# Attention stacks for the next head quads: rounded by ScalarE, subtracted by GpSimd, and made in the turns without scores

### Which function is being tuned?

```
x = x + 0.5 * ffn(layernorm(x))           # two layers of local attention and a gated MLP
x = x + attn(layernorm(x))                # the change acts here
x = x + 0.5 * ffn(layernorm(x))

def attn(x):                              # x (4, 1024, 128), 16 heads of 8
    q, k, v = split_heads(binlinear(x, Wq, bq)), ..., ...   # weights: sign * mean |w|
    att = softmax(einsum('bhtd,bhsd->bhts', q, k) * 8 ** -0.5)
    return binlinear(merge(einsum('bhts,bhsd->bhtd', att, v)), Wp, bp)
```

### Which lines change?

The chunks get a list of turns of their own: the first two are made before turn 0, the other ten in turns 0, 1, 3 to 6 and 11 to 14, which have no score units in the new plan. ScalarE now writes two results of a chunk: the biased value (`whole`, two buffers) and its rounded part. GpSimd subtracts the one from the other, and copies the queries of a quad right after them; VectorE has no part in chunks. TensorE may use a chunk's bank again when ScalarE has read it. GpSimd's selection of `XQ` moves behind the chunks. Scores of a job may start three turns after its last maximum instead of four, and the first value product of a job is put at least two turns behind the last product of the job before instead of one.

```diff
-ROWS_WAIT = 4
-
-CHUNK_AHEAD = (8, 7, 6, 5)
+ROWS_WAIT = 3
+
+CHUNKS_EARLY, CHUNK_SLOTS = 2, (0, 1, 3, 4, 5, 6, 11, 12, 13, 14)
...
-                        at = max(n + 1 + i * step, at + (first + i == 0))
+                        at = max(n + 1 + i * step, at + (2 if first + i == 0 else 0))
...
-        for j in range(1, QUADS):
-            first = next(n for n, slot in enumerate(self.slots) if slot.maximum and self.jobs[slot.maximum[1]].quad == j)
-            for ahead, chunk in zip(CHUNK_AHEAD, CHUNKS_OF):
-                self.slots[first - ahead].chunk = ("chunk", j, *chunk)
+        self.chunks = [("chunk", j, *chunk) for j in range(1, QUADS) for chunk in CHUNKS_OF]
+        for n, chunk in zip(CHUNK_SLOTS, self.chunks[CHUNKS_EARLY:], strict=True):
+            self.slots[n].chunk = chunk
...
+        whole = sb("whole", [P, 2, 512])
...
-                        pe.wait_ge(chunk_freed, len(CHUNKS_OF) * j)
+                        pe.wait_ge(chunk_kept, len(CHUNKS_OF) * j)
...
-                        pe.wait_ge(chunk_freed, plan.chunks.index(before) + 1)
+                        pe.wait_ge(chunk_high, plan.chunks.index(before) + 1)
...
             values(6, 8).then_inc(v_filled, 1)
+            for use in plan.chunks[:CHUNKS_EARLY]:
+                chunk(use)
...
                 if n >= 2:
-                    act.wait_ge(chunk_freed, n - 1)
+                    act.wait_ge(chunk_kept, n - 1)
+                at = i * QUADS + j
+                nc.scalar.activation(whole[:, n % 2, 0:stop - start], e_bank(use)[:, 0:stop - start], ACT.Identity,
+                                     bias=m.row_bias[:, at:at + 1]).then_inc(chunk_whole, 1)
                 nc.scalar.activation(low_high[:, n % 2, 0:stop - start], e_bank(use)[:, 0:stop - start], ACT.Identity,
-                                     scale=m.low[:, i:i + 1], bias=low_bias[:, i * QUADS + j:i * QUADS + j + 1]).then_inc(chunk_high, 1)
+                                     scale=m.low[:, i:i + 1], bias=low_bias[:, at:at + 1]).then_inc(chunk_high, 1)
...
+            for use in plan.chunks[:CHUNKS_EARLY]:
+                take_chunk(use)
...
-                if chunk:
-                    keep_chunk(chunk)
-                chunk = slot.chunk
...
-            pool.wait_ge(chosen, 1)
+            pool.wait_ge(q_clear, QUADS)
+            pool.wait_ge(blocks_s, 2)
+            pool.wait_ge(blocks_v, 2)
+            for n, (_, j, i, start, stop) in enumerate(plan.chunks):
+                pool.wait_ge(chunk_high, n + 1)
+                if n:
+                    pool.wait_ge(chunk_kept, n)
+                nc.gpsimd.tensor_tensor((k_stack[j] if i else queries)[:, start:stop], whole[:, n % 2, 0:stop - start],
+                                        low_high[:, n % 2, 0:stop - start].bitcast(FP32), ALU.subtract).then_inc(chunk_kept, 1)
+                if not i and stop == TQ:
+                    pool.wait_ge(chunk_kept, n + 1)
+                    for h in range(4):
+                        if j > 1 or h:
+                            pool.wait_ge(blocks_p, 4 * (j - 1) + h)
+                        nc.gpsimd.tensor_copy(q_stack[j][block_rows(h), h % 2, :],
+                                              queries[block_rows(h), :].bitcast(FP32)).then_inc(blocks_p, 1)
+                    pool.wait_ge(blocks_p, 4 * j)
```

More of the change, by code:

```diff
@@ L1336, in __init__ @@
         self.number = {use: k for k, use in enumerate(order)}
-        self.chunks = [slot.chunk for slot in self.slots if slot.chunk]
-        self.banked = []
+        self.banked = self.chunks[:CHUNKS_EARLY]
         for slot in self.slots:
@@ L1427, in attention_phase @@
                          cen_banks=(4,), var_banks=(5,))
-        (ring_filled, ring_freed, half_filled, chunk_filled, chunk_high, chunk_freed, high_ready, blocks_v, blocks_s, blocks_p, e_filled, e_done, av_done,
+        (ring_filled, ring_freed, half_filled, chunk_filled, chunk_whole, chunk_high, chunk_kept, high_ready, blocks_v, blocks_s, blocks_p, e_filled, e_done, av_done,
          o_evicted, rd_ready, o_clear, split, chosen, split_x, chosen_x, ones_in, bias_low, q_clear, v_filled, v_taken) = (sem(s) for s in (
-             "ring_filled", "ring_freed", "half_filled", "chunk_filled", "chunk_high", "chunk_freed", "high_ready", "blocks_v", "blocks_s", "blocks_p", "e_filled",
+             "ring_filled", "ring_freed", "half_filled", "chunk_filled", "chunk_whole", "chunk_high", "chunk_kept", "high_ready", "blocks_v", "blocks_s", "blocks_p", "e_filled",
              "e_done", "av_done", "o_evicted", "rd_ready", "o_clear", "split", "chosen", "split_x", "chosen_x", "ones_in",
@@ L1634, in stack @@
                                                       low.bitcast(FP32), ALU.add, ALU.subtract)
[L1636 to L1646, removed]
             def keep_values(half):
@@ L1693, in _ @@
                 nc.vector.tensor_copy(q_stack[0][block_rows(h), h % 2, :], queries[block_rows(h), :].bitcast(FP32)).then_inc(blocks_v, 1)
-            chunk = None
             for n, slot in enumerate(plan.slots):
@@ L1722, in _ @@
             nc.gpsimd.tensor_tensor(XQ[:, :], chosen_part[:, 0, :], chosen_part[:, 1, :], ALU.add).then_inc(chosen_x, 1)
[L1723 to L1730, removed]
         @block.sync
```

### Where does the old version spend its time?

The page is one execution under the profiler, slowest core; times in us unless marked ns, Lnnn a source line. Parts: engine busy times, 40 slices in busy tenths (PEclk is TensorE's granted clock), DMA queues, the critical chain, the costliest instruction groups (busy, mean ns, idle before and its releaser), DMA issues. The chain is left out here.

```text
span 560.9 us, 11394 instructions; the slowest of 8 cores (551.0 to 560.9 us)
## 1 busy us (share of the span) xinstructions
PE 464.4 (83%) x4515; PEld 301.8 (54%) x4515; DVE 393.8 (70%) x531; ACT 346.8 (62%) x590; POOL 186.1 (33%) x147
## 2 busy tenths in 40 slices
PE   5489999999999887689877869888856989879875
PEld 1367777777777765344322322334534767657764
DVE  1677789889788864785775857884148788768852
ACT  4365877686687774322665746777545586576663
POOL 2156967655565400601002020000005654245400
PEclk9688999999999999855798998999888999998997
DMA  7610001000110000000000000000001100000000
GB/s 213 221 39 20 21 22 29 20 20 22 29 29 20 12 2 0 0 1 0 1 2 0 2 2 1 1 3 1 2 16 23 39 11 22 19 20 21 15 10 11
DMA packets 7108, 13.22 MB, mean 24 GB/s; under 512 B 1616, under 2 KB 2576, under 8 KB 7056
## 3 DMA queue, kind: packets, MB, share of 16 engines
q1 hardware_dynamic: 7056, 12.49, 8.6%
HBM read 5.83 MB, written 0.33 MB: 11 GB/s over the span
## 5 line engine op out<-in xcount | busy, mean ns | idle before, releaser
L1663 DVE TENSOR_REDUCE att_neg_max<-psum 128x1 f32<-128x1024 f32 x80 | 97.1, 1223 | 36.1 <-PE psum L1495 36.0
L1624 ACT ACTIVATE att_probs<-psum 128x512 f32<-128x512 f32 x160 | 87.5, 595 | 45.7 <-PE psum L1532 41.3
L1495 PE MATMUL psum<-att_k_stack,att_q_stack 64*128 64x512 f32 x160 | 67.0, 509 | 8.0 <-DVE att_neg_max L1663 5.7
L708 POOL TENSOR_TENSOR f_rot<-f_rot 128x1024 f32<-128x1024 f32 x24 | 57.0, 2376 | 34.6 <-DVE f_rot L1097 34.0
L1532 PE MATMUL psum<-att_q_stack,att_k_stack 64*128 64x512 f32 (+1 forms) x192 | 61.1, 432 | 3.5 <-DVE att_k_stack L1633 3.5
L718 POOL TENSOR_TENSOR f_rot<-f_rot,f_rnorm 128x512 f32<-128x512 f32 x48 | 51.2, 1088 | 25.8 <-ACT f_rnorm L978 24.0
L1551 PE MATMUL psum<-att_probs,vq 128*9 128x256 f32 (+1 forms) x768 | 53.2, 369 | 7.5 <-ACT att_o_sb L1602 7.4
L700 POOL TENSOR_TENSOR f_rot<-f_rot,f_inverse 128x1024 f32<-128x1024 f32 x21 | 39.8, 1897 | 39.4 <-DVE f_inverse L1128 39.4
L1495 PEld LDWEIGHTS psum<-att_k_stack,att_q_stack 64*128 64x128 f32 x160 | 28.0, 217 | 45.8 <-DVE att_neg_max L1663 24.4
L690 POOL TENSOR_TENSOR f_h_low<-xs,f_h_high 64x256 fp32r<-64x256 f32 x16 | 11.2, 701 | 106.4 <-ACT f_h_high L950 105.9
L737 PE MATMUL psum<-wqkv_high,f_h_high 128*128 128x512 f32 x68 | 32.9, 484 | 8.1 <-DVE f_rot L1097 5.3
(11 more groups left out here) (160 smaller groups left out, 1186.2 us busy)
## 6 DMA issues: line engine op xcount, KB each, us to landing
f_v_mix<-f_v_cur SPq DMA_DIRECT2D x48, 128.0 KB, 2.3
late_base<-in_rot SPq DMA_DIRECT2D x1, 1024.0 KB, 10.6
su_wqkv<-in_wqkv SPq DMA_DIRECT2D x1, 768.0 KB, 7.8
spare<-in_wqkv SPq DMA_DIRECT2D x1, 768.0 KB, 14.5
late_w<-in_w SPq DMA_DIRECT2D x1, 684.0 KB, 12.0
X<-in_x_t SPq DMA_DIRECT2D x2, 256.0 KB, 4.2
wo<-in_wo SPq DMA_DIRECT2D x1, 512.0 KB, 12.5
att_q_stack<-att_m_rows SPq DMA_DIRECT2D x32, 1.0 KB
```

The costliest lines, as they stand in the source:

```text
L708: ops.tensor_tensor(rot[n.s % 4][:, :], rot[n.s % 4][:, :], rot2[n.s % 2][:, :], ALU.add).then_inc(add_done, 1)
L1495: last = nc.tensor.matmul(ring(k)[:, kc * 512:(kc + 1) * 512], q_stack[j][half, h % 2, qt * P:(qt + 1) * P], k_stack[j][half, kc * 512:(kc ...
L1624: nc.scalar.activation(probs[:, unit.n % PROBS, :], e_bank(unit), ACT.Exp, scale=float(DH) ** -0.5).then_inc(e_done, 1)
L1663: last = nc.vector.tensor_reduce(neg_max[:, job.quad, row:row + 1], bank, AX.X, ALU.max, negate=True)
```

### How long did it take before?

| | |
|---|---|
| time, median of 3 runs | 561.24 us (560.93 to 561.99) |
| the profiled execution | 562.85 us; span of its slowest core 560.9 us |
| attention phase in that span | about 222 to 404 us |
| TensorE / VectorE / ScalarE / GpSimd busy | 83% / 70% / 62% / 33% |
| VectorE, maximum (128x1024), 80 times | 1.22 us each |
| ScalarE, exponential (128x512), 160 times | 0.60 us each |
| ScalarE, rounded part of a chunk, 12 times | 0.70 us each |
| VectorE, stack of a key / query chunk | 0.74 / 0.54 us |
| GpSimd, 128x512 product elsewhere / 32x640 copy here | 1.09 / 0.71 us |

### What was predicted before the run?

The prediction took TensorE's serial list of turns as the bound from 280 us on, with VectorE pacing the first seven turns. Gains of 9, 7.5, 5 and 1.3 us: 561.2 - 23 + 6 = 544 us, range 537 to 552.

### Did it help?

Run time went down by 3.6%.

The changed kernel takes 541.34 us (540.62 to 542.96) against 561.09 us: ratio 0.9639, 95% interval 0.9614 to 0.9665. The forecast was 544 us, range 537 to 552. The span of the profiled execution is 540.8 us on core 6, the slowest; cores 1, 3, 4, 5 and 7 end between 531.1 and 533.4 us.

What follows compares the result with a forecast made beforehand.

Steps and rivals of the forecast that it cites:

- The bank waits behind VectorE: Attention phase: with a chunk's bank freed by ScalarE's rounding, nearly all of TensorE's waits for it go, 9 us counted.
- The projections leave the full turns: Third and fourth quads: eight chunks leave the full turns, four key chunks and four query chunks, saving TensorE 7.5 us.
- The later first product: Output evictions: ten waits cost TensorE 7.4 us; with the first product a turn later, 5 us of gain counted.
- Scores a turn earlier: Attention phase: one scoreless turn fewer, a gain of about 1.3 us.
- The early turns: First seven turns: six added chunks cost 9 us at half clock; counted as 6 us since the clock may rise earlier.
- GpSimd keeping up: Chunk making: ScalarE's extra pass and GpSimd's subtractions, some 22 us with the copies and over 30 us, stay nearly off the path.

### Why the forecast held, and where two of its steps missed

The time, 541.3 us, lies near the 544 forecast, but two steps were wrong and largely cancelled: that the sum came so close is in part luck. TensorE's list here is one of turns, each with a maximum, up to two units of scores and value products; eight turns make a full job. The main cause of the gain is that TensorE no longer makes the next heads' keys and queries (the "chunks", four for each group of four heads) in turns that are full of scores. Two full jobs held the chunks of the third and fourth group. They fell from 44.1 to 25.4 us on the slowest cores, 18.7 us less; the whole span fell by 20.1 us, with smaller gains and losses elsewhere.

Of these 18.7 us, 2.8 are TensorE's clock: on the slowest core before, it fell to 0.50 for some 3 us in each of the two jobs, and on cores where it did not they took 41.3 us.

- **The bank waits behind VectorE.** Before, TensorE could use a chunk's PSUM bank again only when VectorE had subtracted. Forecast: 9 of 11.2 us of waits go, with the bank freed by ScalarE. Right: 0.7 us of such a wait is left. With the new making alone, in the old turns, the two jobs took 31.9 us, 9.4 less than 41.3, and the kernel took 544.6 us.
- **The projections leave the full turns.** Forecast: 7.5 us, so 16.5 with the waits. Right, a little small: with the new turns (and the two scheduling changes left out) the two jobs took 23.4 us, whoever did the subtraction, 17.9 less than 41.3; 8.5 of them come on top of the waits.
- **The later first product.** The first value product of a job comes a turn later, behind the eviction of the output before it. Forecast: 5 us of eviction waits. Right: with it undone the waits were back at 7.4 us and the median core took 538.5 instead of 533.1 us, 5.4 more.
- **Scores a turn earlier.** Forecast: one turn without scores fewer, a gain of 1.3 us. This step failed, in sign and size: on the median core of the profiled execution the earlier scores cost 13.8 us. The tail behind the last maxima did shorten, by 1.0 us (from 15.0 with the scores put back to 14.0 us). But the first scores of each job now wait for the DMA that puts the negated maxima into the query stack (5.2 us in all), and the turned output (the transpose of a finished job's result) stands in another turn than the transpose of the maxima, with a wait of its own. With the scores put back and all else kept (the last four chunks move a turn with them), a full job took 11.08 us instead of 12.71, the median core 519.3 instead of 533.1 us, the kernel 533.9. What the later product wins is more than given back: jobs without chunks are 1.0 to 1.4 us longer than before the change.
- **The early turns.** Six chunks moved into the first seven turns, before any scores. Forecast: 9 us lost at half clock, counted as 6 because the clock might rise earlier. This step failed: nothing was lost on the slowest core (41.5 us for the first 21 turns, 41.4 before), and a core that keeps its clock won 8 us (33.8). The clock did not rise earlier; on five cores it stayed at full (on one of them from 237 us on), and on three it fell later, at about 247 us instead of 232 to 237, and stayed at half until about 271 us, so that chunks in turn 13 still ran at half clock. Extra projections put into the kernel before, which nothing reads, cut these turns from 41.4 to 31.0 us on cores that then kept the clock (to 34.7 at most on the others) and the kernel from 562.2 to 551.9: TensorE's idle time in the first turns is what had brought the clock down. The Trainium skill, page "TensorE: Matmul & The Clock Gate", section "Part 1: The HAM clock gate", says that the gate sets the clock by how busy TensorE has lately been; these runs agree for the fall.
- **GpSimd keeping up.** Forecast: ScalarE's extra pass and GpSimd's subtractions stay nearly off the path. Right: ScalarE waited 3.4 us for GpSimd's subtractions, in turns without scores. GpSimd's key subtraction took 1.27 us, more than the 1.09 of the product it was judged by.

Each half of the change alone reaches nearly the same time: 544.6 us with the new making in the old turns, 545.0 with the new turns and VectorE still subtracting. In the full turns the two overlap: the place alone removes all that the making could. In the first turns the place needs the making: with VectorE subtracting, the first 21 turns took 47.5 us; with both, and the two scheduling changes left out, 31.2 us, and the median core 524.3 against 541.0.

Left open: 4.7 us of the 20.1 lie in unchanged code. Behind the last product the granted clock of the first 18 us was 0.87 against 0.81; no run parts this. Nor was it tried what makes the clock fall on three cores of the changed kernel and not on the other five; on the three it fell at the same place, 14.0 to 14.2 us behind the first maximum.

### What carries over to other kernels?

Work for a later stage belongs in turns in which the pacing engine has room, but only if whoever finishes it does not stretch those turns: place and hand-over have to be planned together. Judge a stage by the time between two marks that recur, here the casts that drain the transposed maxima once per job, and not by the waits that vanish: here 7.4 us of eviction waits vanished, waits for the DMA and for the maxima took their place, and the four full jobs without chunks still grew from 46.5 to 51.3 us. Before starting a consumer a turn earlier, price the transfer it waits for and see which other work moves into another turn with it.

### What did the runs show of the hardware?

Work that nothing reads made the kernel 1.9% faster. With it TensorE kept 2.4 GHz through the first 21 turns, some 31 us, on three cores, and on the other five it fell for 3 to 10 us; without it the clock was at 1.2 GHz for 24 to 41 us there. At half clock the records show TensorE busy for 18.50 of 18.50 us (246.5 to 265 us, the slowest core before) and the clock still at 0.50, rising only at 274 us; seven cores rose at 273 us or later, one at 255. So a few idle turns cost far more than themselves. The fall differs from core to core with the same program: in the changed kernel three cores were at half clock for some 24 us and the other five for at most some 3 us, and their spans are about 7 us apart.

VectorE's selection of the query tokens (128x640) ended 0.34 to 0.35 us behind the last of GpSimd's memory sets of the stacks on every core of both kernels. It took 1.95 us on the nine of these 16 cores where it started 1.6 us before the end of that set, and 0.57 to 0.70 us on the seven where it started at most 0.4 us before it. The Trainium skill, page "SBUF — State Buffer", section "SBUF: two separate sides", says that the two engines share a port pair which one of them holds for a whole instruction; the trace agrees, as the long ones too end only behind GpSimd's last memory set.
